# A reordered front of an attention and mixture-of-experts layer: skewed sums in three steps, the second batch correlated ahead of the first chunk

**Profile.** The page is one execution under the profiler, slowest core; times in us unless marked ns, Lnnn a source line. Parts: engine busy times, 40 slices in busy tenths (PEclk is TensorE's granted clock), DMA queues, the critical chain, the costliest instruction groups (busy, mean ns, idle before and its releaser), DMA issues.

```text
span 1073.2 us, 21199 instructions
## 1 busy us (share of the span) xinstructions
PE 1021.2 (95%) x6867; PEld 627.5 (58%) x6867; DVE 649.0 (60%) x1506; ACT 380.1 (35%) x773; POOL 439.6 (41%) x506
## 2 busy tenths in 40 slices
PE   5798988999999999999999999999999999999998
PEld 5395563444444454445577777777777764444443
DVE  4814695665435848887755555555555536686866
ACT  3504422443335533333144444444444431111111
POOL 0304082112112332221544445444454427777773
PEclk9958978999999999999999999999999999999999
DMA  9712565564781625141389988899888857999785
GB/s 351 277 51 79 176 230 148 157 188 147 235 236 70 189 96 176 59 129 49 84 249 247 281 264 268 262 250 265 247 250 252 238 173 244 278 315 325 234 247 186
DMA packets 179271, 220.07 MB, mean 205 GB/s; under 512 B 105234, under 2 KB 114356, under 8 KB 178164
## 3 DMA queue, kind: packets, MB, share of 16 engines
q1 hardware_dynamic: 155716, 141.54, 44.0%
q0 software_dynamic: 23472, 77.35, 23.8%
HBM read 124.72 MB, written 70.27 MB: 182 GB/s over the span
## 4 chain that ended last, share of the span: by engine, by line
PE 69%; POOL 11%; issue 6%; DVE 6%; DMA 5%; SPq 2%; ACT 2%; DVEq 0%; POOLq 0%; ACTq 0%
PE bank L864 18%; PE bank L995 17%; POOL arena L1923 11%; PE bank L876 9%; PE bank L1019 9%; PE bank L978 4%; PE bank L752 2%; PE bank L1009 1%; DMA arena<-in_x 1%; PE bank L674 1%; DMA arena<-y_dram,arena 1%; PE bank L1056 1%; PE bank L741 1%; DVE arena L1519 1%; SPq L413 1%
## 5 line engine op out<-in xcount | busy, mean ns | idle before, releaser
L864 PE MATMUL bank<-arena 128*128 128x512 f16 x960 | 219.1, 383 | 2.2 <-ACT arena L1117 2.2
L995 PE MATMUL bank<-arena 128*128 x1716 | 210.9, 273 | 1.2 <-DVE arena L1512 1.0
L995 PEld LDWEIGHTS bank<-arena 128*128 128x128 f16 x1716 | 163.1, 98 | 26.6 <-issue 1.8
L864 PEld LDWEIGHTS bank<-arena 128*128 128x128 f16 x960 | 94.1, 99 | 123.9 <-issue 22.2
L1878 POOL DMA_INDIRECT arena<-xr_dram,arena x143 | 140.6, 983 | 59.0 <-issue 47.6
L1923 POOL DMA_INDIRECT arena<-y_dram,arena x128 | 140.6, 1099 | 57.2 <-issue 35.4
L1056 PE MATMUL bank<-arena 128*128 128x512 f16 x576 | 128.1, 379 | 0.0
L1251 ACT ACTIVATE arena<-arena 128x512 f16<-128x512 f32 x64 | 40.3, 629 | 233.0 <-DVE arena L1781 114.5
L1019 PE MATMUL bank<-arena 128*128 x429 | 115.4, 378 | 0.0
L876 PE MATMUL bank<-arena 128*128 128x512 f16 x480 | 110.1, 379 | 0.6 <-DVE arena L1505 0.6
L1773 DVE SCALAR_TENSOR_TENSOR arena<-arena 128x512 f32<-128x512 f32 x128 | 96.1, 752 | 22.8 <-DMA arena<-y_dram,arena 19.4
(11 more groups left out here) (204 smaller groups left out, 1337.7 us busy)
## 6 DMA issues: line engine op xcount, KB each, us to landing
y_dram<-arena SPq DMA_DIRECT2D x143, 256.0 KB, 4.1
arena<-in_x SPq DMA_DIRECT2D x8, 1024.0 KB, 14.7
xr_dram<-arena SPq DMA_DIRECT2D x16, 512.0 KB, 2.9
x_dram<-arena SPq DMA_DIRECT2D x8, 1024.0 KB, 5.2
arena<-in_gu_w SPq DMA_DIRECT2D x16, 512.0 KB, 3.6
out<-arena SPq DMA_DIRECT2D x32, 256.0 KB, 4.1
arena<-x_dram SPq DMA_DIRECT2D x5, 1024.0 KB
arena<-x1s_dram SPq DMA_DIRECT2D x20, 256.0 KB, 4.6
```

Source lines behind the costliest of these rows:

```text
L864: last = mm(bank[half][:, :], (gu_hi_s, gu_lo_s)[wp][:, c, at:at + H], xt[:, xv * KC + kc, :], start=(n == 0), stop=(n == 3 * KC - 1))
L995: last = mm(bank[2 + j][:, 0:2 * H], rows[:, xv * KC + kc, :], only((gu_hi_r, gu_lo_r)[wp], e, slice(kc * 2 * H, (kc + 1) * 2 * H)), start ...
```

**Timings so far.**

| what | value |
|---|---|
| median of 3 runs | 1067.85 us (1067.71 to 1072.53) |
| profiled execution, its own time | 1075.07 us |
| its span | 1073.2 us |
| granted TensorE clock over the span | 0.971 |
| TensorE busy | 1021.2 us (95%) |
| VectorE, ScalarE, GpSimd busy | 649.0, 380.1, 439.6 us |

**Reference program.**

```python
def _time_delay_agg_inference(v, corr):
    mean_value = jnp.mean(corr, axis=(1, 2))
    weights, delay = jax.lax.top_k(mean_value, top_k)
    tmp_corr = jax.nn.softmax(weights, axis=-1)
    idx = (delay[:, :, None] + jnp.arange(L)) % L
    gathered = jnp.take_along_axis(v[:, None], idx[:, :, None, None, :], axis=-1)
    return jnp.einsum('bk,bkhdl->bhdl', tmp_corr, gathered)
...
c = qf.real * kf.real + 1j * -(qf.imag * kf.imag)
corr = jnp.fft.irfft(c, n=Lq).astype(qt.dtype)
...
sg = xf @ shared_gate_w.T
su = xf @ shared_up_w.T
shared_out = jax.nn.silu(sg) * su @ shared_down_w.T
topk_idx, w, _scores = _route(xf, router_w, correction_bias)
...
x = x + _L0_xattn_ref(_layernorm(x, axis=-1), ctx_1024, ctx_1024, ...)
x = x + _L0_ffn_ref(_layernorm(x, axis=-1), ...)
```

**Change tried.** The order of transfers, of TensorE's work and of the work of the three other engines is changed up to the first chunks. The skewed reads and sums of batch 0 are made in three steps instead of two. The loads of the value and output weights and of blocks 6 and 7 of `x` are issued behind the skewed reads of batch 0. The projections of the second batch are spread between the steps of the sums and the delay chain; `correlate(4)` stands inside the delay chain and `correlate(7)` ahead of the first chunk. The attention of blocks 0 and 1 writes to other banks. Six matmuls on zeros stand ahead of the first projection. VectorE normalises a block of the first four right behind its moments. The splitting of the shared weights 3 to 7 moves to other chunks, and GpSimd adds the output bias in another order.

```diff
@@ -47,6 +47,7 @@
 EARLY = L - BLK
+STEPS = (((0, L // 2), (L // 2, EARLY)), ((0, EARLY),))
 EPS = 1e-5
@@ -79,6 +80,8 @@
 RING = 4
+WEIGHTS = {0: (3, 4), 1: (5,), 4: (6,), 5: (7,)}
+WARM = 6
 ID_MID = S / 2.0
@@ -177,6 +180,7 @@
         s_hb = view(o1 + 4 * KB, [2, 2, BLK], F16)
+        zeros = view(o1, [BLK])
         scores = view(o1 + 8 * KB, [T * E])
@@ -405,42 +409,46 @@
         def _(sp):
+            def x_in(q):
+                sp.dma_start(x_sb[:, TB * q:TB * q + TB, :], x_rows[q]).then_inc(s_x[q], 16)
+
+            sp.dma_start(bias_sb, biases).then_inc(s_kw, 16)
             sp.dma_start(ctx_sb, ctxT).then_inc(s_kw, 16)
             sp.dma_start(wk_sb[:, 0:KC // 2, :], wk[:, 0:KC // 2, :]).then_inc(s_kw, 16)
-            sp.dma_start(bias_sb, biases).then_inc(s_kw, 16)
             sp.dma_start(wk_sb[:, KC // 2:KC, :], wk[:, KC // 2:KC, :]).then_inc(s_kw2, 16)
-            for q in range(NB):
-                sp.dma_start(x_sb[:, TB * q:TB * q + TB, :], x_rows[q]).then_inc(s_x[q], 16)
-                if q == 0:
-                    sp.dma_start(wq_sb, wqT).then_inc(s_qw, 16)
-                    sp.dma_start(c_sb[:, 0:C_J0], const[:, 0:C_J0]).then_inc(s_const, 16)
-                if q == 3:
-                    sp.dma_start(wv_sb, wv).then_inc(s_vw, 16)
-                    sp.dma_start(wo_sb, wo).then_inc(s_ow, 16)
-                    sp.dma_start(c_sb[:, C_J0:C_T], const[:, C_J0:C_T]).then_inc(s_tables, 16)
-                    sp.dma_start(c_t, const[:, C_T:C_END]).then_inc(s_tables, 16)
-                    sp.dma_start(bo_sb, bo).then_inc(s_misc, 16)
-                    sp.dma_start(rt32, routerT).then_inc(s_misc, 16)
-                    sp.dma_start(cb_sb, cb).then_inc(s_misc, 16)
-                    sp.dma_start(cr_sb, const_r).then_inc(s_misc, 16)
+            x_in(0)
+            sp.dma_start(wq_sb, wqT).then_inc(s_qw, 16)
+            sp.dma_start(c_sb[:, 0:C_J0], const[:, 0:C_J0]).then_inc(s_const, 16)
+            for q in range(1, HALF):
+                x_in(q)
+            sp.dma_start(c_sb[:, C_J0:C_T], const[:, C_J0:C_T]).then_inc(s_tables, 16)
+            sp.dma_start(c_t, const[:, C_T:C_END]).then_inc(s_tables, 16)
+            x_in(HALF)
+            sp.dma_start(bo_sb, bo).then_inc(s_misc, 16)
+            sp.dma_start(rt32, routerT).then_inc(s_misc, 16)
+            sp.dma_start(cb_sb, cb).then_inc(s_misc, 16)
+            sp.dma_start(cr_sb, const_r).then_inc(s_misc, 16)
+            x_in(HALF + 1)
...
-                sp.wait_ge(s_pt_sb, 4 * b + 3)
-                sp.dma_start(pt_dram[b][:, M:M + EARLY], pt[b][:, M:M + EARLY]).then_inc(s_ptw[b], 16)
-                sp.wait_ge(s_ptw[b], 16)
-                if b:
-                    sp.wait_ge(s_u, b)
-                    sp.wait_ge(s_lo0, TB)
-                sp.dma_start(skew_c[b][:, 0:EARLY - M], skewed(b, 2 * M - 1, PTW - 1, 0, EARLY - M)).then_inc(s_sk[b], 16)
-                sp.dma_start(skew_d[b][:, M:EARLY], skewed(b, 1, PTW + 1, M, EARLY)).then_inc(s_sk[b], 16)
+                for n, (lo, hi) in enumerate(STEPS[b]):
+                    sp.wait_ge(s_pt_sb, 4 * b + hi // BLK)
+                    sp.dma_start(pt_dram[b][:, M + lo:M + hi], pt[b][:, M + lo:M + hi]).then_inc(s_ptw[b], 16)
+                    sp.wait_ge(s_ptw[b], 16 * (n + 1))
+                    if b:
+                        sp.wait_ge(s_u, b)
+                        sp.wait_ge(s_mm, 28)
+                    sp.dma_start(skew_c[b][:, max(lo - M, 0):hi - M], skewed(b, 2 * M - 1, PTW - 1, max(lo - M, 0), hi - M)
+                                 ).then_inc(s_sk[b], 16)
+                    sp.dma_start(skew_d[b][:, max(lo, M):hi], skewed(b, 1, PTW + 1, max(lo, M), hi)).then_inc(s_sk[b], 16)
...
                 sp.dma_start(pt_dram[b][:, 0:M], pt[b][:, 0:M]).then_inc(s_ptw[b], 16)
-                sp.wait_ge(s_ptw[b], 48)
+                sp.wait_ge(s_ptw[b], 16 * (len(STEPS[b]) + 2))
                 sp.dma_start(skew_c[b][:, EARLY - M:L], skewed(b, 2 * M - 1, PTW - 1, EARLY - M, L)).then_inc(s_sk2[b], 16)
@@ -516,19 +524,23 @@
             skew_late(0)
+            sp.dma_start(wv_sb, wv).then_inc(s_vw, 16)
+            sp.dma_start(wo_sb, wo).then_inc(s_ow, 16)
+            for q in (6, 7):
+                x_in(q)
             candidates_in(0)
...
                 circulant(k, k)
-            next_circulant(2)
             second_norm_out(0, 0)
             turned_in(0, xtb_c[:, 0, :, :])
+            next_circulant(2)
+            x1_out(0)
+            skew_early(1)
             next_circulant(3)
-            for k in range(2):
-                x1_out(k)
-            skew_early(1)
             skew_late(1)
+            x1_out(1)
             second_norm_out(1, 1)
@@ -682,8 +694,6 @@
                         pe.wait_ge(s_mm_sb, 14)
-                    if q >= 6:
-                        pe.wait_ge(s_x1, (q - 6) * TB + TB)
                     for k in range(KC):
@@ -712,13 +722,31 @@
+            def second_k(c):
+
+                project(bank[7][:, c * M:c * M + M], lambda k: wk_sb[:, k, c * P:c * P + P], lambda k: column(ctx_sb, k, 1))
+
+            def second_g(c):
+
+                project(bank[4][:, c * M:c * M + M], lambda k: wq_sb[:, k, c * P:c * P + P], lambda k: column(kT, k, 1))
+
+            def value(b, dst):
+
+                for c in range(KC):
+                    project(dst[:, c * M:c * M + M], lambda k: wv_sb[:, k, c * P:c * P + P], lambda k: column(ctx_sb, k, b))
+
+            def value_out(b, dst):
+
+                project(dst[:, :], lambda k: column(vT, k, b), lambda k: wo_sb[:, k, :])
+
...
-            def sums_early(b):
-                pe.wait_ge(s_sk[b], 32)
+            def sums_early(b, n):
+                lo, hi = STEPS[b][n]
+                pe.wait_ge(s_sk[b], 32 * (n + 1))
                 if b:
                     pe.wait_ge(s_pt_sb, 7)
-                skewed_sums(b, SUMS[b], range(1, EARLY // P - 1))
+                skewed_sums(b, SUMS[b], range(max(lo // P - 1, 1), hi // P - 1))
@@ -753,6 +781,9 @@
+            pe.wait_ge(s_warm, 1)
+            for i in range(WARM):
+                mm(bank[6][:, :], zeros[:, 0:P], zeros, start=True, stop=True)
             pe.wait_ge(s_kw, 48)
@@ -774,8 +805,10 @@
             turn_first(0)
+            pe.wait_ge(s_mm_sb, 9)
+            second_k(0)
+            second_k(1)
             turn_first(1)
-            pe.wait_ge(s_mm_sb, 9)
             correlate(0)
@@ -784,67 +817,64 @@
-            sums_early(0)
-            for c in range(KC):
-                project(bank[7][:, c * M:c * M + M], lambda k: wk_sb[:, k, c * P:c * P + P], lambda k: column(ctx_sb, k, 1))
-            sums_late(0)
+            sums_early(0, 0)
+            second_k(2)
+            second_k(3)
+            sums_early(0, 1)
             pe.wait_ge(s_mm_sb, 13)
-            pe.wait_ge(s_tp_sb, 4 * TB)
             for k in range(KC):
...
-
-            def second_g(c):
-
-                project(bank[4][:, c * M:c * M + M], lambda k: wq_sb[:, k, c * P:c * P + P], lambda k: column(kT, k, 1))
-
...
             second_g(0)
+            second_g(1)
+            sums_late(0)
+            second_g(2)
             pe.wait_ge(s_tables, 32)
             even_parts(0)
-            second_g(1)
+            second_g(3)
             mean_correlation(0)
             turn_first(4)
-            second_g(2)
-            second_g(3)
-            turn_first(5)
             pe.wait_ge(s_vw, 16)
-            pe.wait_ge(s_mm_sb, 14)
-            for c in range(KC):
-                project(bank[6][:, c * M:c * M + M], lambda k: wv_sb[:, k, c * P:c * P + P], lambda k: column(ctx_sb, k, 0))
+            value(0, bank[6])
+            pe.wait_ge(s_mm_sb, 18)
+            correlate(4)
             pe.wait_ge(s_ow, 16)
...
             pe.wait_ge(s_mT_sb, 1)
-            project(bank[7][:, :], lambda k: column(vT, k, 0), lambda k: wo_sb[:, k, :])
+            value_out(0, bank[7])
             pe.wait_ge(s_pt_sb, 4)
...
+
...
             pe.wait_ge(s_st[0], 16)
-            for t, b in enumerate((6, 7, 0, 1)):
-                if b < 2:
-                    pe.wait_ge(s_tp_sb, 6 * TB)
+            for t, b in enumerate((6, 7, 5, 4)):
+                if b == 5:
+                    pe.wait_ge(s_inv, 1)
+                if b == 4:
+                    pe.wait_ge(s_pt_sb, 5)
                 attention(0, t, b)
-            correlate(4)
+            turn_first(5)
             pe.wait_ge(s_x1, 1)
-            for c in range(KC):
-                project(bank[6][:, c * M:c * M + M], lambda k: wv_sb[:, k, c * P:c * P + P], lambda k: column(ctx_sb, k, 1))
-            pe.wait_ge(s_x1, 2)
+            value(1, bank[6])
+            pe.wait_ge(s_x1, 3)
+            correlate(5)
             pe.wait_ge(s_mm_sb, 27)
-            project(bank[7][:, :], lambda k: column(vT, k, 1), lambda k: wo_sb[:, k, :])
+            value_out(1, bank[7])
             turn_first(6)
-            pe.wait_ge(s_inv, 1)
-            correlate(5)
```

(132 more changed lines are left out.)

**Outcome.** New time over old: 0.9764, so faster.

The kernel after takes 1044.91 us (median of 4 runs, 1042.48 to 1046.05) against 1067.78 us before (1067.48 to 1072.53): ratio 0.9764, with a 95% interval of 0.9731 to 0.9797. That is 2.4% faster. The ratio comes from the single runs and is not the quotient of the two medians, which is 0.9786.

A forecast was written before the change was run, and what follows sets the result against it. In the front a serial chain up to the first chunk was the bound, behind it TensorE. Savings of 8 + 11 + 3.6 - 3, put at about 20 to 23 us, gave 1046 us, with a range of 1037 to 1060.

The forecast's parts named there:

- the front's gain: Behind the first chunks TensorE is busy almost without a break, so what the front saves reaches the end nearly whole.
- The sums: Batch 0, last correlation to end of sums: projections moved into waits and early sums begun sooner save 10 to 12 us.
- The delay chain: Between the sums and the attention, 29.9 us from 72.72 to 102.58: same kinds of steps, should change little.
- The rival reading: Filler run, batch 0's sums: idle time brings the half clock; filled, the sums end 8 to 10 us sooner; no chance given.
- VectorE's order: Front, block 3: normalising ahead of block 4's moments starts its turn near 31 instead of 39.07, saving 8 us.
- The last correlation: First chunk: this correlation leaves it for a stretch with idle time, saving 3.60 us.
- the stretch from the attention to the first chunk: 33.4 us, should change little; strongest way to the other side: it stretches by 25 us or so, ending near 1070 us.
- a loss of 2 to 4 us: Front: later loads of blocks 6 and 7, new waits of VectorE and half-clock stretches may give back 2 to 4 us.
- -3 for new waits: The give-back of 2 to 4 us in the front, entered in the sum as -3.

**Why the time came out as forecast, and where the sum was wrong.**

**The main cause.** Two parts of the change carry about four fifths of the gain, which is 25 us by the ratio of 0.9764 and 22.9 us by the medians. The larger is the order of batch 0's skewed sums (columns of a product that is read back skewed from DRAM, added up on TensorE) and of the projections around them: with that order undone alone the kernel took 1058.82 us, ratio 0.9880, 12.4 us more than with the whole change. The other is GpSimd's order of bias adds and weight loads: with it undone alone the kernel took 1054.32 us, ratio 0.9845, 8.6 us more. With both undone it took 1064.11 us, ratio 0.9948, 19.6 us more. Each of these differences is good to some 4 or 5 us either way.

**That the front's gain reaches the end whole: right.** The prediction took TensorE to be the bound behind the first chunks. From the even parts of batch 1 to the end the traces show 896.9 us before and 896.4 after, so nothing was given back. In six further traces, one of the kernel before and five of kernels with parts undone, this stretch took between 894.2 and 897.0 us.

**The sums: right in kind and near in size.** The prediction gave 10 to 12 us to moving the second batch's projections out from between the sums and starting the sums sooner. Undoing it cost 12.4 us. In the traces the stretch from the last correlation to the end of the sums shrank by 9.3 us, from 24.8 to 15.5. The delay chain behind it, in which the largest sums and their delays are found, from the sums to the attention, which the prediction held constant, shrank from 29.9 to 25.0; 1.7 us of this is only where the sums end, since eight one-column matmuls that stood behind them stand between them after the change. With the sums undone the wait of 7.39 us for the skewed reads came back. The rival reading, that idle time brings TensorE to its lower clock and the clock costs the time, was tried by filling that wait with matmuls. The granted clock fell to 0.50 (1.2 GHz) all the same between 54 and 58 us, and the first chunk came 3.05 us sooner, 1.3 us of it from an earlier start of the sums. So it is not the idle time alone that brings the lower clock. How much the half clock costs is not shown by a run; an estimate from the granted clock and the busy time over 50 to 86 us puts some 5 of the 12.4 us on it, which the order brings with it.

**VectorE's order: the step that failed.** The prediction gave 8 us to normalising block 3 ahead of the moments of block 4, since VectorE waited for block 4's data until 35.19 us. With only this order undone the kernel took 1046.11 us, 1.9 us more than with it and inside the intervals. The turn of block 3, its transposition on TensorE, came 2.1 us later, and two things were wrong in the step. The first is how much there was to gain. In the kernel before TensorE stood idle for only 2.24 us ahead of that turn, at 39.07 us; from 31.48 to 36.83 it was at work on the turn of block 2 and a correlation:

```profile
31.48 1.91 PE L688 MATMUL bank<-arena 128*128 128x128 f32 x16
33.23 3.60 PE L698 MATMUL bank<-arena 128*128 128x512 f32 x8
```

VectorE's order ahead of block 3 could give those 2.24 us; a turn near 31 us, as forecast, needed all the blocks ahead of it sooner too. That is where the order did help: with it undone the turn of block 0 already came 2.8 us later (20.60 against 17.80), as VectorE then waited for the data of block 1, until 16.62, before it normalised block 0; in the kernel before it came at 21.89. In a second profile of the kernel before the turn started at 37.82 with no wait. The second is the cause of VectorE's wait: it was put down to VectorE's order, where the arrival of the data also changed. In the kernel with the order undone the statistics of block 4 started at 29.22 us with no wait. The prediction did not ask when block 4 would arrive once loads that stood ahead of it were moved behind the skewed reads. That the moved loads did this is argued from the traces, not shown by a run of its own.

What the order is worth is less settled than the 1.9 us say. With it undone the last step of the sums began 3.1 us later, but ran at full clock in 3.05 us, where it took 4.98 us with the whole change; so only 0.3 us was left at the step behind it. That the clock made up for the delay is luck as far as these traces show.

**The last correlation: right on the work, wrong on the gain.** It was to save 3.6 us by leaving the first chunk. From the start of the first chunk to the second chunk's first half it took 25.3 us before and 24.6 after: of 3.6 us, 0.7 was left, as TensorE now waited 4.29 us for the late skewed reads of batch 1, a kind of wait that took 1.29 us in the first chunk before. This is read from the two traces; no run moved the correlation alone. Where the correlation stands now, the stretch from the attention to the first chunk did not grow but shrank, from 33.4 to 30.5 us; the prediction had feared that it would stretch by 25 us.

**GpSimd's adds: the term that was missing.** In the kernel before, GpSimd made sixteen adds in a row in the first chunk, 19.62 us, and a VectorE instruction of 1.21 us elsewhere took 19.55 us beside them; TensorE later waited 4.69 us for VectorE, in a second profile 5.85 us. After the change the last add ends 1.6 us into the first chunk, and no VectorE instruction of that stretch is over 5 us. With GpSimd's old order put back a VectorE instruction of about 0.6 us took 20.1 us beside the sixteen adds, and TensorE waited 9.40 us for VectorE. The prediction had no term for this; what it had was a loss of 2 to 4 us from later loads, new waits of VectorE and half clock.

**Why the total held.** The forecast terms, 8 for VectorE's order, 11 for the sums, 3.6 for the correlation and -3 for new waits, add up to 19.6 us and not to the 20 to 23 that the prediction made of them. Of these the terms for VectorE's order and the last correlation were some 9 us too high, and the missing gain of 8.6 us on GpSimd and the shorter delay chain stood against them. So the nearness of the forecast, 1046 us against 1044.91, is in good part luck: errors that cancelled, beside one term that was right. What the remaining 5.6 us are made of (the order of loads, the six matmuls at the start, the attention's banks) was not taken apart.

**What to carry to other kernels.**

Before an engine's order is blamed for a wait on data, ask whether the change also moves what stands ahead of that data on the queue, and read how long the engine that sets the time was idle for it: here 2.24 us, where 8 were forecast. Look for instructions that take many times their usual length beside a long run of another engine: an average by line hides them, and here one such instruction out of some 1500 on VectorE held up TensorE by 4.69 us in one kernel and 9.40 us in another. Where a serial chain waits for data that come in parts, as these sums did, start on the first parts and put independent work into the waits.

**What the runs showed of the hardware.**

One VectorE instruction beside a run of sixteen GpSimd adds of 1.26 us each did not slow down by a share but was held until the run was over: for 19.55 and 19.56 us in two profiles of the kernel before, and for 20.1 us in each of the two kernels with GpSimd's old order put back. It happened to a weight split that reads two tensors from SBUF and to a normalising of 512 columns of float32. The Trainium skill says in "GPSIMD Engine Reference", Specifications, that GpSimd shares its SBUF interfaces with VectorE and contends with its instructions that use two SBUF inputs or a 2-port mode. The split that was held has two such inputs, and this agrees. In which mode the normalising ran, the traces do not show. In the kernel after, the timeline of VectorE under a run of eight adds (96.26 to 107.51 us) shows the milder form:

```profile
101.62 0.74 DVE L1495 SCALAR_TENSOR_TENSOR arena<-bank,arena 128x512 f32<-128x512 f32 x1
...
104.52 1.86 DVE L1552 SCALAR_TENSOR_TENSOR arena<-arena 128x1024 f16<-128x1024 f32 x1
106.30 1.76 DVE L1553 SCALAR_TENSOR_TENSOR arena<-arena 128x512 f16<-128x512 f32 x1
```

The instruction that reads a PSUM bank kept its 0.74 us, and the two splits took 1.86 and 1.76 instead of 1.21 and 0.68. GpSimd paid too: its eight adds took 11.25 us here, and 9.82 us in the kernel before, where the VectorE instructions beside them kept their usual times. The length of the run does not decide between the two forms: in the same kernel sixteen adds in a row, from 30.93 to 50.99 us, held nothing, and two normalising instructions beside them took 2.98 us together instead of 1.00. What does decide, no run here shows.

Idle time is not needed for TensorE's granted clock to fall. With sixteen wide matmul passes, 7.03 us in all, put right ahead of the sums with two columns, it was 1.00 up to 50 us, 0.64 from 50 to 54 and 0.50 from 54 to 58, with TensorE busy throughout the last two stretches. Nor do these sums always run at half clock: with only VectorE's order undone their last step ran at full clock, 3.05 us against 4.98.
